# Exponents of the state decay: two products over all states with repeated operands, for 32 small capped products

**Profiler page.** How to read it: one execution, slowest core, us unless ns; L and a number is a source line. 1 busy time by engine, 2 the same in 40 slices (tenths; PEclk the granted TensorE clock), 3 DMA queues, 4 the chain that set the end, 5 groups by cost and what they waited for, 6 DMA issues and landing times.

```text
span 15864.7 us, 124960 instructions
## 1 busy us (share of the span) xinstructions
PE 6280.3 (40%) x37248; PEld 5585.0 (35%) x37248; DVE 5858.1 (37%) x21130; ACT 2220.1 (14%) x4740; POOL 7250.1 (46%) x7236
## 2 busy tenths in 40 slices
PE   3343443433434434344343343443434434334342
PEld 2343332433424334233243342433423324334242
DVE  3343343433434334334343342433433334334242
ACT  1111111111111111111111111111111111111110
POOL 2535445444354453544544435445354454443544
PEclk6565665656656556566565665655656656566565
DMA  1111111111111111111111111111111111111111
GB/s 31 36 26 34 32 27 37 28 32 34 26 36 30 30 36 26 35 31 28 37 28 33 33 26 36 30 31 35 26 35 31 28 37 27 33 32 26 37 28 31
DMA packets 258040, 498.71 MB, mean 31 GB/s; under 512 B 133280, under 2 KB 141472, under 8 KB 257184
## 3 DMA queue, kind: packets, MB, share of 16 engines
q0 software_dynamic: 231424, 474.42, 11.3%
q1 hardware_dynamic: 18656, 13.92, 0.4%
q10 hardware_dynamic: 7296, 1.85, 0.1%
HBM read 487.86 MB, written 1.85 MB: 31 GB/s over the span
## 4 chain that ended last, share of the span: by engine, by line
another core or an unknown queue 30%; issue 30%; DVE 19%; PE 17%; ACT 3%; DVEq 0%; ACTq 0%; DMA 0%; SPq 0%
PE head_bank L891 5%; PE wide_bank L891 4%; PE text_bank L891 3%; PE row_bank L891 3%; DVE state L642 2%; DVE state L638 2%; DVE topi L569 1%; DVE left L556 1%; DVE topi L568 1%; PE mix_bank L891 1%; DVE found L645 1%; ACT L752 1%; DVE topv L550 1%; DVE topv L562 1%
## 5 line engine op out<-in xcount | busy, mean ns | idle before, releaser
L359 POOL DMA_INDIRECT G<-table,rows x7232 | 7249.9, 1002 | 8548.4 <-DVE spread L670 4463.8
L891 PE MATMUL head_bank<-spread,G 128*128 128x128 f32 x14464 | 2258.9, 326 | 29.4 <-issue 29.4
L891 PEld LDWEIGHTS head_bank<-spread,G 128*128 128x128 f32 x14464 | 2174.5, 240 | 55.2 <-issue 40.6
L891 PE MATMUL text_bank<-hid,wide 128*128 128x77 f32 x2048 | 455.3, 392 | 2299.1 <-ACT hid L752 2299.1
L891 PEld LDWEIGHTS text_bank<-hid,wide 128*128 128x128 f32 x2048 | 405.7, 294 | 2348.7 <-ACT hid L752 2348.7
L891 PE MATMUL mix_bank<-xbc,slim 16*128 16x113 f32 x256 | 76.3, 448 | 2780.7 <-issue 2689.4
L891 PEld LDWEIGHTS mix_bank<-xbc,slim 16*128 16x128 f32 x256 | 59.1, 318 | 2797.9 <-issue 2705.8
L891 PE MATMUL text_bank<-sq,wide 128*128 128x77 f32 x640 | 210.2, 427 | 2070.5 <-issue 1822.8
L433 DVE TENSOR_TENSOR sq<-cen,rstd 128x77 f32<-128x77 f32 x256 | 60.6, 237 | 2284.1 <-issue 2103.4
L891 PEld LDWEIGHTS text_bank<-sq,wide 128*128 128x128 f32 x640 | 147.7, 287 | 2131.3 <-issue 1915.2
L429 DVE TENSOR_TENSOR cen<-xt,text_bank 128x77 f32<-128x77 f32 x256 | 59.4, 232 | 2128.7 <-remote 1889.0
(11 more groups left out here) (173 smaller groups left out, 11015.6 us busy)
## 6 DMA issues: line engine op xcount, KB each, us to landing
G<-table,rows POOLq DMA_INDIRECT x7232
xin<-patches SPq DMA_DIRECT2D x64, 108.0 KB
wide<-wide_w SPq DMA_DIRECT2D x1, 3677.0 KB, 12.9
tok_i<-tokens SPq DMA_DIRECT2D x64, 38.5 KB
fused<-res ACTq DMA_DIRECT2D x64, 28.2 KB
slim<-slim_w SPq DMA_DIRECT2D x1, 528.5 KB, 15.0
```

The costliest lines, as they stand in the source:

```text
L359: g.indirect_dma_start(out=G[:, t, :], out_offset=None, in_=table, in_offset=bass.IndirectOffsetOnAxis(ap=rows[:, p, t:t + 1], axis=0)).th ...
L891: return t.matmul(o, lhsT, rhs, start=start, stop=stop)
```

**Timings so far.**

| what | value |
|---|---|
| time, median of 3 | 10076.44 us |
| span of the profiled execution | 15864.7 us |
| PE busy in it | 6280.3 us (40%) |
| VectorE (DVE) busy | 5858.1 us (37%) |
| ScalarE (ACT) busy | 2220.1 us (14%) |
| GpSimd (POOL) busy | 7250.1 us (46%) |
| DMA | 498.71 MB, mean 31 GB/s |

**Task.**

```python
def _mamba(x, W_in, conv_w, conv_b, W_x, W_dt, b_dt, A_log, D, W_out):
    ...
    dt = jax.nn.softplus(dt @ W_dt + b_dt)
    A = -jnp.exp(A_log)                       # 128 channels x 16 states
    dA = jnp.exp(dt[..., None] * A)
    dBx = dt[..., None] * Bm[:, :, None, :] * xi[..., None]
    def step(h, ins):
        dA_t, dBx_t, C_t = ins
        h = dA_t * h + dBx_t
        y = jnp.einsum('bdn,bn->bd', h, C_t)
        return (h, y)
    ...
# later, for every token: 8 heads x 16 rows of two tables
k = jnp.einsum('bnhk,bnhkd->bnhd', kv_scores, keys_table[ind])
v = jnp.einsum('bnhk,bnhkd->bnhd', kv_scores, values_table[ind])
```

**Patch.** The 32 products of 112 elements each, which capped `dt` at a bound per channel and state and multiplied it by `a_neg`, are replaced by one product per direction over 16 x 112 elements. Its operands are `dt`, repeated over the states, and `a_neg`, repeated over the tokens. The cap and its setup (`dt_cap`, with one exponential) are gone.

```diff
-        dt_cap = sb("dt_cap", [128, 2 * NS])
...
-            v.tensor_scalar(dt_cap[:, :], W('a_log'), -CAP_LOG_MAX, LOG_MAX, ALU.max, ALU.min)
             v.tensor_scalar(a_neg[:, :], W('a_log'), LOG_MAX, None, ALU.min).then_inc(setup_v, 1)
...
-            v.tensor_scalar(dt_cap[:, :], dt_cap[:, :], DECAY_END, None, ALU.mult)
...
                 for r, d in enumerate("fb"):
-                    for n in range(NS):
-                        c = r * NS + n
-                        ins = v.tensor_scalar(decayed[:, r, n, 1:T], dt[:, r, 1:T], dt_cap[:, c:c + 1],
-                                              a_neg[:, c:c + 1], ALU.min, ALU.mult)
-                    ins.then_inc(*mix_v.of(f"dt_a_{d}"))
+                    v.tensor_tensor(decayed[:, r, :, 1:T], dt[:, r:r + 1, 1:T].to_broadcast([128, NS, T - 1]),
+                                    a_neg[:, r * NS:(r + 1) * NS].unsqueeze(2).to_broadcast([128, NS, T - 1]),
+                                    ALU.mult).then_inc(*mix_v.of(f"dt_a_{d}"))
                 v.tensor_tensor(dtx[:, :, :], dt[:, :, :], act[:, 0:2, :], ALU.mult).then_inc(*mix_v.of("dtx"))
...
-            a.activation(a_neg[:, :], a_neg[:, :], ACT.Exp)
-            a.activation(dt_cap[:, :], dt_cap[:, :], ACT.Exp, scale=-1.0).then_inc(setup_a, 1)
+            a.activation(a_neg[:, :], a_neg[:, :], ACT.Exp).then_inc(setup_a, 1)
```

More of the change, by code:

```diff
@@ L45 @@
 LOG_MAX = 87.0
-CAP_LOG_MAX = 83.0
-DECAY_END = 104.0
 COLS = ['b_upd', 'b_f', 'norm_g', 'norm_b', 'decay', 'eps', 'iota']
```

**Estimate beforehand.** The prediction took GpSimd's issue of gathers as the bound, with VectorE off the path. Two new products delaying gathers 1.4 us each, 2.8 us x 64 = 180 us, gave 10,255 us, range 9,810 to 10,330.

**After the run.** Slower: a run takes 0.8% more time than it did.

| kernel | time, median | ratio to before (95% interval) |
|---|---|---|
| before | 10076.83 us | |
| changed | 10155.78 us (10154.41 to 10158.0) | 1.008 (1.0068 to 1.0092) |

The change makes the kernel 79 us slower, 1.2 us for each of the 64 turns. The forecast was 10,255 us, 178 us slower: the direction was right, the size was not. Single executions of two of the kernels (the one before, and the one with each product made twice) lasted 23,924 and 19,579 us, at a granted clock of 1.0 where the others have 0.66 or less, and nothing is concluded from them.

The account below looks back on a forecast made before the run.

Parts of the forecast that it names:

- What binds: GpSimd's issue of gathers: 141 us a batch, stretched by VectorE's long operations to about 155, close to the timed 157.4.
- What the change saves on VectorE: In each batch, 32 small products (8.1 us) give way to two of 2.02 us; VectorE gains 4.1 us, off the path.
- VectorE's chain as the bound: Rival: VectorE's chain paces a batch, GpSimd has slack, 4.1 us come off 64 times: 9,815 us; faster given 0.40.
- What the products cost: Each new product, reading two SBUF operands while gathers are issued, delays them 1.4 us: 2.8 us x 64 = 180 us.

**Why the direction was right and the size wrong.**

**The main cause.** GpSimd's issue of the 113 gathers a turn sets the pace of this kernel, and each of the new VectorE products, which reads both operands from SBUF, holds the gather that meets it until it ends. The change put two such products of 2.02 us into each turn. With nothing changed but the factor `a_neg` moved to PSUM, the kernel took 10066.1 us instead of 10155.8, the gathers' busy time fell from 7739.8 to 7656.9 us, and the span by the same 83 us. The 83 us are 103 us that the two products add to the gathers, less 20 us that the gathers lose less elsewhere; the timed loss against the kernel before is 79 us.

The Trainium skill, "SBUF — State Buffer", section "Who interferes with whom", says that VectorE's second SBUF input comes through the read interface that it shares with GpSimd, and so contends with GpSimd instructions that read SBUF. The traces agree: with the factor in PSUM none of the 190 gathers that start inside a product takes more than 0.95 us. The same section infers that a `tensor_tensor` leaves descriptor generation alone. The GpSimd instruction of an indirect gather, which also reads its row numbers from SBUF, is held here (0.94 us became 1.63 to 1.76); which part of it waits, the trace does not tell.

**What binds: right.** The forecast took the 157.4 us a turn of an execution without the profiler, not the profile's 248, and set beside it 113 gathers at 1.25 us plus some 14 us that long operations hold up, 155 us. In the profile after, GpSimd never waits for anyone past its first gather. The profile of before showed GpSimd idle for 73 us a turn around the end of the key search and 25 us more without a releaser:

```profile
7945.68 0.94 POOL L359 DMA_INDIRECT G<-table,rows  x1 [25.24 <-issue]
...
8040.17 0.94 POOL L359 DMA_INDIRECT G<-table,rows  x1 [73.22 <-DVE spread L670]
```

A turn of 157.4 us has no room for that beside 141 us of gathers. The nearest trace, of the kernel before with its small products made twice (10063 us), has no such gap, and its gathers are stretched by 841 us in all, 13 us a turn. The profiled executions of all the other kernels here were within 0.2% of their times, so the profiler alone does not lengthen an execution by 57%; why this one was longer is not known.

**What the change saves on VectorE: right, and worth nothing.** The 4.1 us a turn are off the path. With the 32 small products made twice, 8.1 us more of VectorE a turn, the kernel took 10065.3 us against 10075.0 before. The way in which the kernel would have got faster, VectorE's chain as the bound (9,815 us), falls with that; the forecast had still given 0.40 to a faster kernel.

**What the products cost: the step that missed.** The forecast gave "each new product 1.4 us of delay: 2.8 us x 64 = 180 us". This term of the sum was mis-sized. In the trace after, in 63 of the 64 turns (the first has no gathers there yet), the gather that meets the first product loses 0.94 us on average and the one that meets the second 0.69: 1.6 us a turn, 103 us in all in place of 180. The 1.4 us was scaled from one scan that held its gather for 2.9 of 3.9 us. But a held gather ends 0.82 us after the operation that holds it, and alone it takes 0.944 us, so it stands still after its first 0.12 us. What a hold costs is then the length of the operation less the time that it has run by that moment, and that time, up to the 1.25 us between two gathers, does not shrink with the length. A product of 2.02 us met at a random point would cost 2.02 - 1.25 / 2 = 1.4 us, an estimate; these are met late. From the end of an operation that held a gather it is 0.82 us to the gather's end, 0.30 us of gap and 0.12 us until the next gather stands still: 1.24 us in all. The second product ends 1.94 us after the first, so it costs 1.94 - 1.24 = 0.70 us, measured 0.69. For the first product the small two-operand `dt` operation just ahead of it (0.40 us, its gather 1.12 us long) does the lining-up in most turns: in 44 of 63 the held gather starts about 1.1 us into the product and loses 0.81 us, in the other 19 it loses 1.25. That is read from the trace and was not isolated. The length of the piece was: with both products joined into one of 3.89 us the kernel took 10238.0 us, 82 us more for the same elements.

**What was given back: not in the sum.** The gathers held by other operations lost less with the products in the way than without, by 20 us: all the gathers' time above 0.944 us each, summed over the trace, is 913 us after the change, 103 of it at the products, against 830 us with the factor in PSUM (830 - (913 - 103) = 20). Half of the 20 us is at the scans and half at the products of 2048 elements in the key search. That a stream of gathers which is shifted once meets the next long operation at another point would explain it; it was not tested. The last 9 us, 10066 with the factor in PSUM against 10075 before, are within the interval (0.9981 to 1.0001).

**What the theory did not foresee.** With the products split into 32 short ones, still with two SBUF operands, the kernel took 10299.2 us, slower than with two. There a gather, once held, stays held to the end of the run, so "until the operation ends" is too narrow a rule, and why a gather passes between two products of 2.02 us is open.

**What to carry to other kernels.**

Where GpSimd issues a stream of DMAs and sets the pace, count VectorE's operations by what they read, not by their sum: here one SBUF tensor operand cost GpSimd next to nothing, two did, and moving a small factor into PSUM took the cost away (10155.8 to 10066.1 us). Do not trade many one-operand operations for fewer two-operand ones to save VectorE time that nobody waits for. Size a hold by its length less the offset at which a gather meets it, and not by a share of its length. When a profile is much longer than the timed execution, rebuild the pace of the suspected engine from undisturbed stretches (count times start-to-start distance) and compare it with the timed period, before believing its idle time.

**What the runs showed of the hardware that was not expected.**

- 32 products of 112 elements with two tensor operands from SBUF ran 188 ns apart (6.02 us / 32), the capped ones with two per-partition scalars 254 ns apart (6.34 / 25). The two-operand form is the faster one for VectorE, and by far the worse one for GpSimd.
- Reading the repeated factor from PSUM costs VectorE nothing: two products took 3.95 us from PSUM and 3.96 us from SBUF.
- One product over 3584 elements took 3.89 us, two over 1792 took 3.96 us; joining them saved VectorE 0.07 us a turn and cost the gathers 1.4 us a turn ((7830.4 - 7739.8) / 64).
